# Head-gate sums taken by ScalarE's exponential, row 0's part transfers on three queues, the zero comparison on VectorE, and a new instruction order

## The chip, the cores and the metric

The kernel runs on all 8 cores of one Trainium2 chip. Every core computes the same program on its own share of the batch: 4 of the 32 rows, and no core waits for another. A time is the device time, in microseconds (us), of the slowest core. A profiled execution also gives every core's span, from its first to its last instruction, and the clock that TensorE was granted.

## What is computed

32 images of 64x64 give 4 tokens each (a patch convolution and a GELU), 128 text tokens are put behind them, and the 132 tokens go through a single-head attention and then through the block below, both on normalized input and with a residual:

```python
sx = jnp.einsum('bsh,ndh->bnsd', x, hl_w) + hl_b[None, :, None, :]   # 4 heads, 16 wide
pad = sx == 0
q = jnp.einsum('bnsd,neod->bneso', sx, wq)                            # 4 queries ("experts") a head
k = jnp.einsum('bnsd,nod->bnso', sx, wk)
v = jnp.einsum('bnsd,nod->bnso', sx, wv)
att = softmax(jnp.einsum('bnesd,bntd->bnest', q, k) * d ** 0.5 + causal)
qkv = jnp.where(pad[:, :, None], 0.0, jnp.einsum('bnest,bntd->bnesd', att, v))
...
gs = softmax(out @ gate_w + gate_b)                 # gates over the 4 experts
hn = layernorm(sum_e out[e] * gs[e] + resid, ln_g, ln_b)
hx = relu(where(pm, 0, fx @ fc1_w.T + fc1_b)); hx = where(pm, 0, hx @ fc2_w.T + fc2_b)
fout = layernorm(hx + fx, fnorm_g, fnorm_b)
fg = softmax(fout @ fgate_w.T)                      # one gate a head: the head gates
return fout * fg[..., None]                         # per head
```

## The kernel before, in words

A core's 4 batch rows ("row 0" to "row 3") pass through four stages. There is no scheduler at run time: each engine runs one list of instructions in the order in which the code emits them, and semaphores join the lists. The functions `row1`, `row2`, `row3` and `last_row`, which exist on each engine, give that order by hand (`row0` too, in the kernel before).

- **Front.** Convolution, first normalization, the shared attention for rows (0, 1) and then (2, 3). The image tokens of all rows are a small tile of their own (names with `k_` or `tok_`).
- **Split.** `project(b)` makes q and k of row b in fp32 in PSUM. They are split into three bf16 parts: ScalarE writes the high part (L809), VectorE takes the rest (`take_rest`, L1206), ScalarE writes the middle part (L814), VectorE the low part (L1211). Every part is sent by DMA to several places of two stacks, `qstack` and `kstack`: 6 sends of queries and 6 of keys a row, issued by SP (`send_parts`, L553 and L555) and POOL (`send_keys`).
- **Rows.** `pass1(b, k)` computes row b's scores once, in three pieces, so that VectorE can take row maxima from PSUM (`row_max`, L1218). `split_max` splits the maxima into three bf16 parts `mparts` (L1224 to L1230), PE turns them, ScalarE copies them out (`m_out`), and POOL sends them by DMA into `qstack` for rows 0 to 2 (`send_maxima`). `pass2(b, k)` repeats the scores with the maxima subtracted (four pieces), ScalarE takes the exponential (`exp_main`, L852), `weigh_b` multiplies by the values (L1798), VectorE's `mask_out` (L1245) applies the pad mask `nz`, PE turns the result (`turn_out`, L1814) and ScalarE writes it out (`tile_out`, L866). The last 4 tokens of each row go through small operations of their own (`tail_scores`, `tail_max`, `tail_weigh`, `mask_tail`).
- **Token part.** For four groups of token tiles (g = 0 to 3) a chain of about 23 small steps: expert gates, `mix`, first layernorm (`square1`, `var1`, `deviation1` with a power on POOL at L608, `norm1`), `fxT`, `first` and `hidden`, `second` and `masked`, second layernorm, `head_gates`, `hexp`, `result`. The table `C_PLAN` gives each step of each group a number: the whole part is the point at which a call `token_part(point)` emits it, the fraction its order among the others of that point.

`keep_warm(n)` issues n matmuls of 128x512 on constants into an unused bank (L1503). `WARM`, `C_WARM` and `FILL1` say how many stand at which place.

The mask `nz` is `sx == 0` for all rows, computed by POOL (L674) between `send_keys(3)` and `send_maxima(0)`. The head gates of a group take four steps: VectorE's logits and maxima, ScalarE's exponential `hexp` (L896), VectorE's sum (L1386) and its reciprocal (L1388), and then the product that is the result (L1396).

Of the kernel before, what the change touches and what calls it, by code (L numbers as in the profile page):

```python
# [75 lines left out]
POOL_KEYS = (2, 3, 4, 5)  # L76
POOL_QUERIES = {0: (3, 5)}
SENDS = 2 * PAIRS - len(POOL_KEYS)
# [8 lines left out]
    "gates": (11.976, 15.994, 17.41, 18.103),  # L87
    "gexp": (13.967, 16.0, 17.383, 20.963),
    "mix": (15.97, 17.41, 18.027, 20.96),
    "square1": (15.976, 19.07, 20.924, 21.086),  # L90
    "var1": (15.97, 17.437, 20.924, 21.143),
    "deviation1": (16.03, 20.71, 20.964, 26.26),
    "norm1": (17.407, 18.063, 21.083, 26.197),
    "turn1": (19.07, 20.961, 24.111, 26.915),
    "fxT": (19.133, 18.03, 24.09, 27.127),
    "nonzero": (19.103, 20.927, 21.209, 26.23),
    "first": (19.103, 21.179, 26.263, 27.693),
    "hidden": (18.06, 21.086, 26.194, 26.939),
    "second": (20.68, 24.114, 26.933, 27.696),
    "masked": (18.106, 24.117, 26.227, 27.005),  # L100
    "center2": (24.147, 26.909, 27.66, 28.736),
    "square2": (24.126, 26.82, 27.663, 28.773),
    "var2": (24.144, 26.23, 26.936, 28.767),
    "deviation2": (26.82, 26.883, 26.945, 27.63),
    "head_gates": (26.2, 26.96, 27.157, 28.797),
    "affine": (26.88, 26.972, 27.603, 27.669),
    "hexp": (26.96, 28.767, 28.797, 28.803),
    "result": (26.883, 27.633, 28.773, 28.797),
# [38 lines left out]

class Marks:
# [15 lines left out]
V8 = Marks("sum inv r res")  # L164
# [36 lines left out]
def fusion_kernel(nc, x, txt, tokw, ca, c128, c64, fc, masks, out):  # L201
    ctx = ExitStack()
    with ctx:
# [151 lines left out]
        hsum = sb("hsum", [P, GT])  # L355
# [126 lines left out]
        stack_in = [sem(f"s_stack_in{b}") for b in range(B)]  # L482
        keys_in = [sem(f"s_keys_in{b}") for b in range(B)]
# [50 lines left out]
        def _(sp):  # L534
# [48 lines left out]
        def _(pool):  # L583
# [100 lines left out]
        def _(act):  # L684
# [1429 lines left out]
```

## Time and profile before

| | us |
|---|---|
| three executions, median | 98.02 |
| their lowest and highest | 97.81, 98.82 |
| the profiled execution | 98.96 |
| its span, on its slowest core (core 0) | 97.2 |
| what lies around the span | 1.76 |
| spans of cores 1 to 7 | 94.9 to 95.2 |
| busy on core 0: PE, DVE, ACT, POOL | 82.8, 63.8, 39.6, 34.1 |

A line of the trace gives, in us from the start of the span, when an instruction began and how long it ran; L numbers are lines of the kernel before. DVE is VectorE, ACT ScalarE, POOL GpSimd, PE TensorE, PEld its weight load, and SP the engine that issues most DMAs.

### The profile page before, as it was taken

What the parts mean: (1) busy time and instruction counts of PE and PEld (TensorE: products, weight loads), DVE (VectorE), ACT (ScalarE), POOL (GpSimd) and SP (SyncE); (2) the same over time, 40 slices, a digit from 0 to 9 for tenths busy, and PEclk for the clock granted to TensorE, in tenths of its full rate; (3) what the DMA queues carried; (4) which work ended last, traced back from release to release, by engine and by line L of the source; (5) the groups of instructions that cost most, each with busy time, mean ns of one, the idle gap of its engine ahead of it and who ended that gap; (6) DMA issues with size and microseconds to landing.
All of it is one profiled execution on the core that took longest, in us unless ns stands there. A gap on an engine that the chain in (4) does not pass through costs nothing.

```text
span 97.2 us, 1823 instructions; the slowest of 8 cores (94.9 to 97.2 us)
## 1 busy us (share of the span) xinstructions
PE 82.8 (85%) x613; PEld 47.9 (49%) x613; DVE 63.8 (66%) x233; ACT 39.6 (41%) x115; POOL 34.1 (35%) x68
## 2 busy tenths in 40 slices
PE   5999669799889999994779999999997969999500
PEld 1337245376348677662414566656436534655200
DVE  5840674927910727399886782499789999646762
ACT  0602751630335377702247448446755241330310
POOL 7200424000500899893202601000310604559760
PEclk9999999999999999999985999999999999955555
DMA  2967810000000167533333200000000000000001
GB/s 18 309 146 69 290 40 0 0 7 0 0 3 0 49 150 107 115 75 82 93 91 86 70 1 1 9 7 0 0 0 0 3 0 0 0 0 14 0 20 29
DMA packets 6811, 4.57 MB, mean 47 GB/s; under 512 B 2220, under 2 KB 6505, under 8 KB 6802
## 3 DMA queue, kind: packets, MB, share of 16 engines
q1 hardware_dynamic: 5554, 3.39, 15.7%
q10 hardware_dynamic: 576, 0.62, 2.3%
q0 software_dynamic: 672, 0.44, 2.0%
q8 instruction: 5, 0.08, 0.3%
q14 instruction: 4, 0.03, 0.2%
HBM read 2.11 MB, written 0.14 MB: 23 GB/s over the span
## 4 chain that ended last, share of the span: by engine, by line
PE 52%; DVE 26%; ACT 9%; issue 5%; DMA 3%; POOL 2%; DVEq 0%; POOLq 0%
PE bank L1503 10%; PE bank L1760 5%; PE bank L1766 4%; PE bank L1798 3%; DMA qstack<-mpartsT 3%; PE bank L1814 3%; PE bank L1876 2%; ACT probs L717 2%; DVE rest L1206 2%; DVE om L1314 2%; DVE mx L1218 2%; PE bank L1736 2%; PE bank L1899 2%; DVE parts L1211 2%; ACT parts L814 2%
## 5 line engine op out<-in xcount | busy, mean ns | idle before, releaser
L1503 PE MATMUL bank<-idle 128*128 128x512 bf16 x71 | 21.3, 431 | 1.2 <-DVE idle L991 1.2
L608 POOL TENSOR_TENSOR rs<-var,half_neg 128x4 f32<-128x4 f32 (+1 forms) x8 | 9.3, 1172 | 20.5 <-DVE var L1326 18.5
L852 ACT ACTIVATE pT<-bank 128x512 f32<-128x512 f32 x16 | 9.4, 587 | 5.4 <-PE bank L1766 5.1
L1503 PEld LDWEIGHTS bank<-idle 128*128 128x128 bf16 x71 | 6.9, 108 | 9.2 <-issue 4.0
L640 POOL DMA_DIRECT2D kstack<-parts x16 | 8.4, 531 | 6.0 <-ACT parts L809 5.4
L608 POOL TENSOR_TENSOR rstd<-var,half_neg 128x4 f32<-128x4 f32 x4 | 4.1, 1024 | 17.1 <-DVE var L1014 10.1
L1218 DVE TENSOR_REDUCE mx<-bank 128x4 f32<-128x512 f32 (+1 forms) x12 | 7.9, 681 | 0.4 <-PE bank L1740 0.4
L1760 PE MATMUL bank<-masks_sb 128*128 128x512 bf16 x16 | 6.6, 411 | 0.8 <-DMA qstack<-mpartsT 0.8
L1766 PE MATMUL bank<-qstack,kstack 99*128 99x512 bf16 (+1 forms) x16 | 6.6, 414 | 0.0
L1206 DVE TENSOR_TENSOR rest<-bank,parts 128x396 f32<-128x396 f32 x4 | 2.3, 568 | 6.0 <-ACT parts L809 6.0
L665 POOL DMA_DIRECT2D qstack<-mpartsT x3 | 1.8, 615 | 12.3 <-ACT mpartsT L845 12.3
L1736 PE MATMUL bank<-kstack,qstack 96*128 96x64 bf16 (+1 forms) x64 | 5.0, 214 | 0.5 <-DVE mx L1218 0.5
L1736 PEld LDWEIGHTS bank<-kstack,qstack 96*128 96x128 bf16 x64 | 3.8, 105 | 2.7 <-DVE mx L1218 0.9
L1814 PEld LDWEIGHTS bank<-k,u_sb 128*128 128x128 f32 x32 | 4.3, 197 | 0.4 <-DVE u_sb L1241 0.2
L1814 PE MATMUL bank<-k,u_sb 128*128 128x84 f32 x32 | 4.4, 279 | 0.0
L1740 PE MATMUL bank<-masks_sb 128*128 128x256 bf16 (+1 forms) x12 | 3.9, 328 | 0.0
L1211 DVE TENSOR_TENSOR parts<-rest,parts 128x396 bf16<-128x396 f32 x4 | 2.3, 571 | 2.4 <-ACT parts L814 2.4
L717 ACT ACTIVATE probs<-bank,nmax 128x132 f32<-128x132 f32 x8 | 2.3, 371 | 3.6 <-DVE nmax L1024 3.6
L814 ACT ACTIVATE parts<-rest 128x396 bf16<-128x396 f32 x4 | 2.1, 533 | 2.6 <-DVE rest L1206 2.6
L1798 PE MATMUL bank<-pT,va 128*32 128x512 f32 x24 | 3.2, 604 | 0.0
L1899 PE MATMUL bank<-w,zT 64*128 64x80 f32 x10 | 2.9, 405 | 0.4 <-DVE zT L1352 0.4
L1876 PE MATMUL bank<-hT,fc_sb 65*64 65x128 f32 (+1 forms) x8 | 2.5, 399 | 0.8 <-DVE hT L1346 0.8
(251 smaller groups left out, 184.1 us busy)
## 6 DMA issues: line engine op xcount, KB each, us to landing
qstack<-parts SPq DMA_DIRECT2D x22, 66.0 KB, 2.7
k<-in_c SPq DMA_DIRECT2D x1, 522.5 KB
masks_f<-in_masks SPq DMA_DIRECT2D x1, 264.0 KB, 4.9
kstack<-parts POOLq DMA_DIRECT2D x16, 16.5 KB, 3.4
text<-in_txt ACTq DMA_DIRECT2D x2, 128.0 KB, 5.3
tokw_sb<-in_tokw ACTq DMA_DIRECT2D x1, 224.0 KB, 3.5
tokw_sb<-in_tokw SPq DMA_DIRECT2D x1, 192.0 KB, 3.9
kA<-in_ca SPq DMA_DIRECT2D x1, 136.0 KB, 5.7
```

The lines of the kernel that those rows point to most:

```text
L608: return pool.tensor_tensor(rs, var, half_neg[0:rows, 0:n], ALU.pow)
L640: pool.dma_start(kstack[b][in_stack(i)], parts[b][0:P:2, part, QH:PCOLS]).then_inc(keys_in[b], 16)
L852: act.activation(pT[b % 2][:, n, :], banks[2 + n % 2][:, :], ACT.Exp).then_inc(s_ex, 1)
L1218: dve.tensor_reduce(dst, banks[k % 2][:, :].rearrange("p (a t) -> p a t", t=keys), axis=AX, op=ALU.max).then_inc(s_p1_free, 1)
L1503: pe.matmul(bank[:, :], idle[:, 0:P], idle[:], start=True, stop=True)
L1736: pe.matmul(bank[:, i * keys:(i + 1) * keys], qstack[b][0:ROWS, n, cols], kstack[b][0:ROWS, n, 0:keys], start=(i == 0), stop=False)
L1760: pe.matmul(bank[:, :], ident_bf, mask_cols, start=True, stop=False)
L1766: pe.matmul(bank[:, :].rearrange("p (h q) -> p h q", h=NE // 2), kstack[b][0:rows, n, 0:MAIN], by_half(b, n, rows), start=False, stop=True ...
L1798: mm = pe.matmul(banks[4][HP * n:HP * (n + 1), :], va[:, b, n, :], pT[b % 2][:, n, :], start=True, stop=True)
L1814: mm = pe.matmul(bank[0:rows, e * OC:(e + 1) * OC], src, c("wo")[:, e * OC:(e + 1) * OC], start=True, stop=True)
L1876: pe.matmul(c_bank(g)[0:D, 0:n], fc_sb[:, D:2 * D], hT[:, g, 0:n], start=True, stop=True).then_inc(s_fc2, 1)
L1899: mm = pe.matmul(dst, zT[g][:, cols], w2[:], start=False, stop=(t == size(g) - 1 or not early(g)))
```

## The change

- **Head gates.** `hexp` gives ScalarE's exponential an accumulator output `hsum[g]`, one small tile a group; VectorE's separate sum over 4 heads goes.
- **Zero comparison.** `nz` is computed by VectorE (`nonzero_heads`), between `take_rest(1)` and `low(0)`, no longer by POOL.
- **Row 0's transfers.** Its 12 sends go from SP (6), POOL (4) and ACT (2). Before they went from SP (6) and POOL (6). Rows 1 to 3 keep 8 on SP and 4 on POOL.
- **Order.** All engines' lists are rearranged, by hand and by `C_PLAN`; the numbers of idle matmuls change.

```diff
-POOL_KEYS = (2, 3, 4, 5)
-POOL_QUERIES = {0: (3, 5)}
+POOL_KEYS = ((2, 3, 5), (2, 3, 4, 5), (2, 3, 4, 5), (2, 3, 4, 5))
+POOL_QUERIES = ((4,), (), (), ())
+ACT_QUERIES = {0: (5,)}
+ACT_KEYS = {0: (0,)}
...
-    "var1": (15.97, 17.437, 20.924, 21.143),
+    "var1": (13.937, 19.076, 20.958, 21.056),
...
-C_WARM = {('turn1', 0): 3, ('turn1', 1): 8, ('second', 2): 2}
+C_WARM = {('turn1', 0): 4, ('turn1', 1): 9}
...
-FILL1 = {(0, 0): 2, (1, 1): 2, (2, 0): 1}
+FILL1 = {(1, 1): 1}
...
-WARM = {'text_norm': 5, 'text_norm2': 0, 'inputs': 18, 'text_keys': 1, 'token_norm': 1, 'token_queries': 2, 'probs': 2, 'ones': 2, 'token_probs': 0, 'attended': 8, 'norm2': 3, 'heads': 2, 'parts': 8, 'shared_token_probs': 0, 'tail': 0, 'maxima': 1}
+WARM = {'text_norm': 5, 'text_norm2': 1, 'inputs': 15, 'text_keys': 0, 'token_norm': 0, 'token_queries': 1, 'probs': 3, 'ones': 4, 'token_probs': 3, 'attended': 9, 'norm2': 0, 'heads': 0, 'parts': 7, 'shared_token_probs': 3, 'tail': 3, 'maxima': 0}
...
             send_keys(0)
+            send_keys(1)
             gather4(1)
-            send_keys(1)
             send_keys(2)
+            send_maxima(0)
             send_keys(3)
-            pool.wait_ge(s_hlc, 1)
-            pool.wait_ge(s_kag, KAG.at(0, "sx"))
-            pool.tensor_scalar(nz[:].rearrange("p b t -> p (b t)"), sxT[:, 0:B * S], 0.0, 0.0, ALU.is_equal, ALU.is_equal).then_inc(s_nz, 1)
-            send_maxima(0)
             send_maxima(1)
...
-                    ex = act.activation(hg[g][:, t], hg[g][:, t], ACT.Exp, bias=hm[g][:, t:t + 1])
+                    ex = act.activation(hg[g][:, t], hg[g][:, t], ACT.Exp, bias=hm[g][:, t:t + 1], accum_out=hsum[g][:, t:t + 1])
...
-            split(0)
+
+            high(0)
+            mid(0)
+            high(1)
+            send_stack(0, 1)
+            mid(1)
             exps(1)
-            split(1)
-            split(2)
+            high(2)
             values_out()
+            probs_turned(1)
+            mid(2)
...
+                dve.tensor_scalar(nz[:].rearrange("p b t -> p (b t)"), sxT[:, 0:B * S], 0.0, 0.0, ALU.is_equal, ALU.is_equal).then_inc(s_nz, 1)
...
-                dve.tensor_reduce(hsum[:, 0:n], hg[g][:, 0:n], axis=AX, op=ALU.add).then_inc(s_v8, 1)
-                need("sum")
-                dve.reciprocal(hinv[:, 0:n], hsum[:, 0:n]).then_inc(s_v8, 1)
+                if g > 0:
+                    dve.wait_ge(s_v8, V8.all(g))
+                dve.reciprocal(hinv[:, 0:n], hsum[g][:, 0:n]).then_inc(s_v8, 1)
...
             def row2():
 
+                norm2(1)
+                tok_norm2(1)
+                mask_tail(1)
                 row_max(2, 0)
-                norm2(1)
+                mask_out(0)
                 row_max(2, 1)
-                mask_tail(1)
-                tok_norm2(1)
-                mask_out(0)
```

VectorE in the split stage, before. `rest` and `parts` are the two VectorE steps of the split, with the row's number behind the name; `nmax` is the maximum of the second shared attention, `k_max` and `k_q` belong to its image tokens, `mx0` are row 0's maxima.

```order
L1206 TENSOR_TENSOR rest0<-bank0,parts0 128x396
L1211 TENSOR_TENSOR parts0<-rest0,parts0 128x396
L1024 TENSOR_REDUCE nmax<-bank2 128x2
L1024 TENSOR_REDUCE nmax<-bank3 128x2
L1206 TENSOR_TENSOR rest1<-bank4,parts1 128x396
L1211 TENSOR_TENSOR parts1<-rest1,parts1 128x396
L1206 TENSOR_TENSOR rest2<-bank0,parts2 128x396
L1211 TENSOR_TENSOR parts2<-rest2,parts2 128x396
L1114 TENSOR_REDUCE k_max<-bank6 16x1
L1118 TENSOR_TENSOR k_q<-kA,k_p 16x16
L1206 TENSOR_TENSOR rest3<-bank4,parts3 128x396
L1211 TENSOR_TENSOR parts3<-rest3,parts3 128x396
```

The same place of VectorE's list, after (line numbers are those of the changed kernel).

```order
L1232 TENSOR_TENSOR rest0<-bank0,parts0 128x396
L1044 TENSOR_REDUCE nmax<-bank2 128x2
L1044 TENSOR_REDUCE nmax<-bank3 128x2
L1232 TENSOR_TENSOR rest1<-bank4,parts1 128x396
L1227 TENSOR_SCALAR nz<-sxT 128x528
L1237 TENSOR_TENSOR parts0<-rest0,parts0 128x396
L1237 TENSOR_TENSOR parts1<-rest1,parts1 128x396
L1232 TENSOR_TENSOR rest2<-bank0,parts2 128x396
L1134 TENSOR_REDUCE k_max<-bank6 16x1
L1237 TENSOR_TENSOR parts2<-rest2,parts2 128x396
L1244 TENSOR_REDUCE mx0<-bank0 128x8
L1232 TENSOR_TENSOR rest3<-bank4,parts3 128x396
```

The low parts of rows 0 and 1 moved behind `rest1` and the comparison, and row 0's first maximum moved ahead of row 3's split.

VectorE at the start of row 2, before. `xn2` and `k_xn2r` end the second normalization of rows 2 and 3, `mx2` are row 2's maxima, `u_tail` is `mask_tail`, `u_sb0` is `mask_out(0)`.

```order
L1047 TENSOR_REDUCE var2<-sq2 128x4
L1138 TENSOR_REDUCE k_var2<-k_sq2 16x1
L1218 TENSOR_REDUCE mx2<-bank0 128x8
L1051 TENSOR_TENSOR xn2<-xc2,rstd2 128x256
L1218 TENSOR_REDUCE mx2<-bank1 128x4
L1254 TENSOR_TENSOR u_tail<-bank7,nz 128x2x4x2
L1143 TENSOR_TENSOR k_xn2r<-k_xc2,k_rs2 16x128
L1245 TENSOR_TENSOR u_sb0<-bank4,nz 128x512
```

The same place, after.

```order
L1067 TENSOR_REDUCE var2<-sq2 128x4
L1158 TENSOR_REDUCE k_var2<-k_sq2 16x1
L1071 TENSOR_TENSOR xn2<-xc2,rstd2 128x256
L1163 TENSOR_TENSOR k_xn2r<-k_xc2,k_rs2 16x128
L1280 TENSOR_TENSOR u_tail<-bank7,nz 128x2x4x2
L1244 TENSOR_REDUCE mx2<-bank0 128x8
L1271 TENSOR_TENSOR u_sb0<-bank4,nz 128x512
L1244 TENSOR_REDUCE mx2<-bank1 128x4
```

Row 2's first maximum moved behind the two normalizations and `mask_tail(1)`.

PE at the end of the rows, before. `pT0` holds row 2's exponentials here, so the line with `pT0,va` is `weigh_b(2)`; the lines with `mpartsT3` are in `pass2(3, 0)` and `pass2(3, 1)`.

```order
L1760 MATMUL bank2<-masks_sb 128x512
L1764 MATMUL bank2<-mpartsT3,masks_sb 128x128 x4
L1766 MATMUL bank2<-qstack3,kstack3 128x512
L1760 MATMUL bank3<-masks_sb 128x512
L1764 MATMUL bank3<-mpartsT3,masks_sb 128x128 x4
L1766 MATMUL bank3<-qstack3,kstack3 128x512
L1798 MATMUL bank4<-pT0,va 32x512 x4
```

The same place, after.

```order
L1823 MATMUL bank4<-pT0,va 32x512 x4
L1785 MATMUL bank2<-masks_sb 128x512
L1789 MATMUL bank2<-mpartsT3,masks_sb 128x128 x4
L1791 MATMUL bank2<-qstack3,kstack3 128x512
L1785 MATMUL bank3<-masks_sb 128x512
L1789 MATMUL bank3<-mpartsT3,masks_sb 128x128 x4
L1791 MATMUL bank3<-qstack3,kstack3 128x512
```

`weigh_b(2)` moved ahead of the first two pieces of `pass2(3)`.

## Rows read from the trace of the kernel before

**Rows 1.** Spans of the first two cores, with their mean granted clock.

```profile
core 0: 97.2 us, clock 0.918
core 1: 95.2 us, clock 0.946
```

**Rows 2.** Core 0's stretches: busy us of PE, PEld, DVE, ACT, POOL, granted clock, DMA.

```profile
50.00:55.00 5.00, 5.00 (x33) 1.89 (x31) 3.67 (x14) 3.61 (x11) 2.01 (x3) 0.66 0.36 91
85.00:90.00 5.00, 5.00 (x17) 2.85 (x17) 2.82 (x18) 1.15 (x4) 3.82 (x5) 0.50 0.03 7
```

**Rows 3.** The same columns for core 1.

```profile
50.00:55.00 5.00, 4.84 (x55) 2.42 (x54) 4.19 (x15) 3.53 (x11) 2.16 (x3) 1.00 0.32 82
```

**Rows 4.** Core 0's chain of waits: start, us, what.

```profile
1.18 6.45 PE bank L1503 x18
...
49.07 0.39 PE bank L1760
...
86.98 0.97 PE bank L1503 x2
```

**Rows 5.** Core 0's timeline of the start: start, us, engine, line, operation, idle before.

```profile
1.19 0.42 SPq L537 DMA_DIRECT2D tokw_sb<-in_tokw  x1
...
6.18 0.75 PEld L1503 LDWEIGHTS bank<-idle 128*128 128x128 bf16 x4 [0.17 <-issue]
```

**Rows 6.** DMA issues: KB, us to landing.

```profile
tokw_sb<-in_tokw SPq DMA_DIRECT2D x1, 192.0 KB, 3.9
qstack<-parts SPq DMA_DIRECT2D x22, 66.0 KB, 2.7
```

**Rows 7.** Core 0's timeline of the split stage.

```profile
35.34 0.57 DVE L1206 TENSOR_TENSOR rest<-bank,parts 128x396 f32<-128x396 f32 x1 [1.28 <-ACT parts L809]
36.84 1.24 SPq L553 DMA_DIRECT2D qstack<-parts  x2
38.71 0.57 ACT L727 ACTIVATE probsT<-bank 128x512 f32<-128x512 f32 x1
42.52 2.02 POOL L674 TENSOR_SCALAR nz<-sxT 128x528 f32<-128x528 f32 x1
43.62 0.95 DVE L1224 CAST mparts<-mx 128x16 bf16<-128x16 f32 x1
45.02 0.17 DVE L1230 TENSOR_TENSOR mparts<-mrest,mparts 128x16 bf16<-128x16 f32 x1
```

**Rows 8.** Groups of one line and shape: busy us, mean ns | idle before.

```profile
L1218 DVE TENSOR_REDUCE mx<-bank 128x4 f32<-128x512 f32 x8 | 5.4, 680 | 0.0
L814 ACT ACTIVATE parts<-rest 128x396 bf16<-128x396 f32 x4 | 2.1, 533 | 2.6 <-DVE rest L1206 2.6
L1188 DVE CAST masks_sb<-masks_f 128x528 bf16<-128x528 f32 x1 | 0.4, 417 | 0.0
```

**Rows 9.** Core 1's timeline, DVE, from row 0's maxima to row 2's.

```profile
45.14 0.17 DVE L1230 TENSOR_TENSOR mparts<-mrest,mparts 128x16 bf16<-128x16 f32 x1
52.91 0.20 DVE L1138 TENSOR_REDUCE k_var<-k_sq 16x1 f32<-16x65 f32 x1
53.04 0.67 DVE L1218 TENSOR_REDUCE mx<-bank 128x8 f32<-128x512 f32 x1
54.16 0.43 DVE L1051 TENSOR_TENSOR xn<-xc,rstd 128x256 f32<-128x256 f32 x1 [0.45 <-POOL rstd L608]
```

**Rows 10.** Core 1's timeline, the end of row 3, four engines.

```profile
66.89 0.58 ACT L852 ACTIVATE pT<-bank 128x512 f32<-128x512 f32 x1
68.61 1.03 POOL L608 TENSOR_TENSOR rs<-var,half_neg 128x4 f32<-128x4 f32 x1 [8.78 <-DVE var L1326]
69.13 1.07 PE L1798 MATMUL bank<-pT,va 128*32 128x512 f32 x8
77.40 0.27 DVE L1346 SCALAR_TENSOR_TENSOR hT<-bank,fx_nz 64x128 f32<-64x128 f32 x1
```

**Rows 11.** Core 0's timeline, the last head gates.

```profile
94.47 0.16 DVE L1386 TENSOR_REDUCE hsum<-hg 128x1 f32<-128x4 f32 x1 [0.36 <-ACT hg L896]
```

More of the change, by code:

```diff
@@ L86 @@
 C_PLAN = {
[L87 to L90, printed above, removed]
-    "var1": (15.97, 17.437, 20.924, 21.143),
[L92 to L108, printed above, removed]
@@ L109 @@
-    "send": (24.126, 26.942, 26.191, 28.8)}
-C_WARM = {('turn1', 0): 3, ('turn1', 1): 8, ('second', 2): 2}
+    "gates": (11.976, 15.994, 17.437, 18.103),
+    "gexp": (13.967, 16.0, 19.106, 20.931),
+    "mix": (15.97, 17.41, 19.13, 20.961),
+    "square1": (12.006, 19.07, 18.076, 20.934),
+    "var1": (13.937, 19.076, 20.958, 21.056),
+    "deviation1": (18.043, 20.954, 20.964, 26.26),
+    "norm1": (17.407, 18.073, 20.964, 24.108),
+    "turn1": (19.1, 20.961, 21.209, 26.939),
+    "fxT": (19.109, 18.076, 24.144, 26.939),
@@ new lines @@
+    "nonzero": (19.103, 20.934, 24.177, 26.23),
+    "first": (20.957, 21.086, 26.161, 27.693),
+    "hidden": (18.06, 21.11, 24.18, 26.913),
+    "second": (20.961, 24.117, 26.912, 27.696),
+    "masked": (18.106, 21.179, 26.227, 27.005),
+    "center2": (24.147, 26.82, 26.972, 28.706),
+    "square2": (26.823, 26.909, 27.035, 28.773),
+    "var2": (24.147, 26.23, 26.942, 28.767),
+    "deviation2": (26.82, 26.883, 26.945, 27.633),
+    "head_gates": (26.2, 26.975, 27.157, 28.797),
+    "affine": (26.88, 26.99, 27.603, 27.669),
@@ L163 @@
 V7 = Marks("hp yn hr max")
-V8 = Marks("sum inv r res")
+V8 = Marks("inv r res")
 M4 = Marks("high rest mid low")
@@ L354, in fusion_kernel @@
         hm = [sb(f"hm{g}", [P, GT]) for g in range(CGROUPS)]
-        hsum = sb("hsum", [P, GT])
+        hsum = [sb(f"hsum{g}", [P, GT]) for g in range(CGROUPS)]
         hinv = sb("hinv", [P, GT])
@@ L814, in mid, with send_stack @@
                 act.activation(parts[b][:, 1, :], rest[b][:], ACT.Copy).then_inc(s_mid, 1)
+            def send_stack(b, part):
+                act.wait_ge((s_high, s_mid, s_low)[part], b + 1)
+                for i in ACT_QUERIES.get(b, ()):
+                    if Q_PART[i] == part:
+                        act.dma_start(qstack[b][in_stack(i)], parts[b][:, part, 0:QH]).then_inc(s_act_in, 16)
+                for i in ACT_KEYS.get(b, ()):
+                    if K_PART[i] == part:
+                        act.dma_start(kstack[b][in_stack(i)], parts[b][0:P:2, part, QH:PCOLS]).then_inc(s_act_in, 16)
             def exp_tail(b):
@@ L965, in last_row @@
                 token_part(18)
-            def split(b):
-                high(b)
-                mid(b)
-            split(0)
+            high(0)
[3 more added lines that the diff above has]
+            mid(1)
             exps(1)
-            split(1)
-            split(2)
+            high(2)
             values_out()
+            probs_turned(1)
+            mid(2)
             probs_turned4(1)
-            probs_turned(1)
+            high(3)
             tok_probs(1)
-            split(3)
-            row0()
+            mid(3)
+            tok_turned(1)
+            tail_queries(0)
+            m_out(0)
+            exp_tail(0)
             row1()
@@ L1174, in _ @@
             tok_variance()
+            tok_norm()
             center1(1)
-            tok_norm()
             tok_keys()
@@ L1476, in residuals @@
                 dve.tensor_copy(om[0:RT, 1, :, NE], banks[6][0:RT, P + D:2 * P]).then_inc(s_resid, 1)
-            def split(b):
-                take_rest(b)
-                low(b)
-            split(0)
+            take_rest(0)
             maxima(1)
-            split(1)
-            split(2)
-            tok_max(1)
+            take_rest(1)
+            nonzero_heads()
+            low(0)
+            low(1)
+            take_rest(2)
+            tok_max(1)
+            low(2)
+            row_max(0, 0)
+            take_rest(3)
+            row_max(0, 1)
+            low(3)
             tok_blocks(1)
-            split(3)
-            row0()
+            row_max(0, 2)
+            split_max(0)
+            add_h1(1)
+            tail_max(0)
             row1()
```

174 lines of the change are left out of this document (88 added, 86 removed).

## The prediction, as written before the changed kernel ran

> **What bounds the kernel now.** I read the cores first. The profiled execution took 98.96 us, 97.2 of them on core 0; core 1 ran the same program in 95.2 [rows 1]. The stretches say where core 0 lost: from 50 to 55 us its granted clock was 0.66 of full speed, core 1's 1.00 [rows 2, 3]. The full and the halved level are 2.4 and 1.2 GHz, so core 0 spent about two thirds of this stretch at the lower one. That is a loss of 2.0 us of span that this program can have or not have; core 1 is the kernel without it, 95.2 + 1.76 around the span = **96.96**. The median of the three runs, 98.02, lies 1.06 above that and 0.94 below the profiled execution, and the lowest, 97.81, is 0.85 above it: some core loses in every execution shown. From 85 us on the clock is 0.50 in any case [rows 2].
>
> The chain of waits then shows three kinds of time. At its start and near its end stand idle matmuls, 6.45 us for 18 and 0.97 for two [rows 4]: there PE's list itself is the path. In the split stage the path goes through VectorE: parts, maxima, the split of the maxima, and a DMA to `pass2`'s first matmul at 49.07 [rows 4, 7]. In the token part VectorE, POOL's powers and PE take turns, with POOL at 1.03 us for a power even of a small tile [rows 10].
>
> **The change part by part.** The base is core 1's 96.96; I add the terms to it.
>
> *Front.* The idle matmuls at the start go from 18 to 15. The last of them run at the short spacing: four weight loads from 6.18 on in 0.75 [rows 5], about 0.21 each. The convolution behind them needs transfers of which the last is issued at 1.19 [rows 5] and takes 3.9 [rows 6], so it lies in place by 5.2, ahead of 1.18 + 6.45 - 0.64 = 6.99. So the removal counts in full: **-0.64**. Its bounds are 0 (something else of the front is late by as much) and -0.64. The other fills of the front change by one or two each way, 0.22 apiece, beside waits for VectorE and POOL; I cost these at 0.
>
> *Split.* VectorE's list gets the comparison, and loses the order row by row. The comparison costs 0.42 there by the cast of 128x528 [rows 8]; 0.2 (a short step) and POOL's 2.02 [rows 7] are the bounds. It stands where VectorE was idle for 1.28 us ahead of `rest1` or, in the new order, ahead of row 0's low part, so it is hidden [rows 7]; uncovered it would cost those 0.42. ScalarE issues two sends between `high(1)` and `mid(1)`: SP's two in a row took 1.24 [rows 7], so about 1.25 on ScalarE, which then waits for PE's values in any case (`values_out` now stands behind `project(2)` and seven idle matmuls, to about 36.9 by my count of PE's list). I cost them at 0, at most 1.25.
>
> The end of this stage is `split_max(0)`. After: ScalarE copies `probsT` from about 38.1 (38.71 before [rows 7]; one idle matmul fewer and less ahead of the transposes), 0.57, then `mid(2)`, 0.53 [rows 8]: 39.2. From there VectorE has no wait left: `low(2)` 0.57, three maxima at 0.68, `rest3` 0.57, `low(3)` 0.57, `k_q` 0.17, and the split of the maxima, four short steps of 0.17 with gaps, 0.74: 4.66, so 43.9 instead of 45.2. Of these 1.3 us, 0.78 are one row: the cast at 43.62 took 0.95 where the short steps behind it take 0.17, and it ended at 44.57, when POOL's comparison did (42.52 + 2.02 = 44.54) [rows 7]. Without the comparison on POOL this wait goes.
>
> The Trainium skill says in "SBUF — State Buffer", section "SBUF: two separate sides", that GpSimd and VectorE share one pair of ports as an exclusive lock, and in the same section that a VectorE copy in a two-port mode keeps GpSimd from writing the descriptors of the DMAs that it issues. The first half is what the cast's row agrees with. The second half speaks against the change: the comparison on VectorE may now hold POOL's sends of row 1 back, by at most the comparison's own 0.42 as an estimate from the cast's row; no run here shows this, and the sum by it would be 0 to 0.42 longer.
>
> *What becomes of it in row 2.* On core 1 VectorE ran from the end of `split_max(0)`, 45.31, to the end of `k_var`, 53.11, 7.8 in all, and then took row 2's first maximum at 53.04 while POOL made the powers; `xn` came at 54.16 after a wait of 0.45 for POOL [rows 9]. After the change the same set of steps ends 1.1 to 1.5 earlier, at 51.6 to 52.1. But now both normalizations and `mask_tail(1)` stand ahead of that maximum: VectorE waits some 1.03 for the first power [rows 10], and `mask_tail(1)` waits for PE's `tail_weigh(1)`, which follows `weigh_b(0)`. So the maximum begins at about 54.0 and `pass1(2, 2)` about 0.2 later than on core 1. The split's gain is given back here: **+0.2**, and +0.4 more at `split_max(2)`, which now has `mask_out(0)` and the tails ahead of it, of which I take half, since row 3's maxima do not wait for it: together **+0.4**. Bounds: -1.4 (all of it carried through) and +0.6.
>
> *Rows 3 and the token part.* `var1(0)` moves behind the gates of group 1, and its power of 1.03 on POOL [rows 10] now begins about 0.5 later, while `norm1(0)` stays right behind `mask_out(2)` and waits for it: +0.5. `mask_tail(3)` stands behind the start of group 0's steps less well covered and `var1(1)` ahead of `mix(2)`: +0.2. I take **+0.7** for `hidden(0)`, which was at 77.40 [rows 10]; bounds 0 and +1.4, since `weigh_b(2)`, moved ahead of two pieces of `pass2(3)`, can end up to 1.8 us earlier and give `mask_out(2)` sooner.
>
> *End.* The two idle matmuls behind `second(2)` go: 0.97 of the chain on core 0, at the halved clock [rows 2, 4], of which I take 0.85, since the last group's first layernorm must be there by then. The sum over heads goes: 0.16 with its start [rows 11], 0.18 as a step of the last group and 0.08 in the group before it, where it stands in the chain: -0.25. What ScalarE adds for the accumulator no row shows; I take 0 and bound it by 0 and one more 0.30 a step. **-1.1**; bounds -0.2 and -1.3.
>
> Sum: 96.96 - 0.64 + 0.4 + 0.7 - 1.1 = 96.3. The clock's loss is what decides about the rest. In the new order PE's list is fuller from 42 to 50 us (row 0's maxima no longer wait, `pass1(1, 2)` moves ahead of the tails, three fills in place of none behind `pass2(0, 3)`), which is the stretch ahead of core 0's fall; so I take it as not lost on most executions, with a small share left: **96.5**.
>
> The page "DMA: Bandwidth & Descriptors", section "Issuing engines are not separate DMA queues", of the Trainium skill says that DMAs from several engines end up on the same 16 DMA engines and that only the issue time is saved. Here the three queues would then save issue time only: SP's row 0 has six sends before and after, and by that rule this edit alone is worth 0.
>
> **The rivals.**
>
> *The clock still falls on some core.* For: it did in all four executions shown, as the times say, and PE still has idle stretches between its fills. Against: seven of eight cores of the profiled execution did not show it. It gives 96.3 plus 0.7 to 2.0: 97.0 to 98.3, and with the upper bounds of row 2 up to 98.8. I name 97.8.
>
> *PE waits where it had cover, and the clock goes with it: slower.* `weigh_b(2)` needs row 2's last exponential. Before, that ran at 66.89 to 67.47 and `weigh_b(2)` began at 69.13, with two pieces of `pass2(3)` between [rows 10], 1.8 us of cover. Now `weigh_b(2)` stands ahead of them, and ScalarE has `tail_probs(3)`, `tile_out(1)` and `m_out(3)` ahead of the exponential, some 1.3 us that partly stood behind it. PE then waits; by itself that costs less than the 1.8 us, but a wait in a dense stretch is what may take the clock, at 2.0 us as on core 0. The price: 96.3 + 0.8 (the wait, and `pass2(3)` behind it) + 1.8 to 3.0 (clock there, and earlier on another core): 98.9 to 100.1, I name 99.4. It decides once the exponential ends over 1 us after PE stands at `weigh_b(2)`.
>
> *The split's gain is carried through.* If `mask_tail(1)` and the powers are ready when VectorE comes to them, row 2 begins 1.1 us earlier and the rows follow: 96.3 - 1.1 = 95.2. Against: POOL's 1.03 lies bare in VectorE's list.
>
> *The transfers decide.* Three queues land row 0's stacks at other times, and `pass1(0, 0)` waits for the last; SP's sends take 2.7 to land [rows 6]. Row 1's sends of POOL now stand ahead of its other work. If the stacks come late by the length of one send, 0.6, this reaches `split_max(0)`, but the split's slack at row 2 takes it up: inside the first range.
>
> **How the numbers follow.** A run of this kernel can tell about 1% (0.98 us) from no change. The forecast (95.6 to 97.0) has 0.54, the clock's fall (97.0 to 98.8) 0.24, the slower case 0.12, the gain carried through 0.08, others 0.02. Over 1% faster means under 97.04: 0.54 + 0.08 = 0.62. Within 1%, up to 99.0: the clock's case and a little of the slower one, 0.26. Slower: 0.12. The range takes in the carried gain at its lower end and the clock's fall at its upper: 95.0 to 98.7. The forecast's own range is 95.6 to 97.0.
>
> **What would show it.** Right: the start's idle matmuls end at about 7.0; the first cast of `split_max(0)` takes 0.17 and its last step ends near 43.9; VectorE waits about 1 us for POOL ahead of `xn2` at row 2; no core shows a clock under 0.9 between 45 and 60 us; the last group has no step between `hexp` and the reciprocal. Wrong: a core with a fallen clock in the rows, PE waiting at `weigh_b(2)` for `exp_main`, or the first `pass1` waiting for a send.

## The result, and the profile after

| | before | changed |
|---|---|---|
| median, four executions each, us | 97.99 | 103.0 |
| lowest and highest | 97.81, 98.82 | 102.09, 103.9 |
| profiled execution | 98.96 | 102.09 |
| its spans | 94.9 to 97.2 | 95.2 to 100.2 |

The ratio is 1.0405, with an interval of 1.0304 to 1.0506: 4% slower, far outside the range of 95.0 to 98.7. The ratios here and below leave out executions marked as slow (of the changed kernel those of 103.84 and 103.9), the medians hold all of them.

The spans and granted clocks of the changed kernel answer to [rows 1]: the cores with the lower clock have the longer spans, and one core of eight, core 2, is undisturbed.

```profile
core 0: 97.1 us, clock 0.890
core 1: 99.0 us, clock 0.876
core 2: 95.2 us, clock 0.945
core 3: 97.3 us, clock 0.891
core 4: 100.2 us, clock 0.863
```

Stretches of the slowest core, with the columns of [rows 2] (the third number from the end is the granted clock). The clock is at its lower level of 1.2 GHz in two places: in the front, from 14.7 us here, and in the split stage and row 1, from 42.0 to 55.7 us.

```profile
10.00:15.00 5.00, 3.03 (x19) 2.20 (x21) 3.26 (x12) 1.53 (x5) 1.70 (x3) 0.97 0.36 101
15.00:20.00 5.00, 5.00 (x28) 3.11 (x28) 3.12 (x12) 2.69 (x9) 0.63 (x2) 0.69 0.02 3
35.00:40.00 5.00, 3.48 (x31) 2.63 (x32) 1.45 (x4) 3.30 (x10) 3.65 (x9) 1.00 0.64 100
40.00:45.00 5.00, 4.78 (x33) 3.09 (x32) 3.74 (x11) 0.53 (x1) 0.17 (x1) 0.70 0.39 95
45.00:50.00 5.00, 4.47 (x38) 3.10 (x38) 2.77 (x8) 1.21 (x5) 2.60 (x5) 0.50 0.41 100
50.00:55.00 5.00, 4.49 (x33) 1.55 (x31) 3.59 (x16) 2.32 (x7) 0.50 (x1) 0.50 0.28 74
```

Read in stretches of 1 us, seven cores fall between 10 and 22 us (all but core 2), five between 42 and 56 (cores 1, 3, 4, 6, 7). In the kernel before it was one core, from 50 to 54 [rows 2]. I call it a fall when the clock of such a stretch is under 0.97 ahead of 80 us; from some point between 81 and 91 us on every core of every kernel here runs at the lower level.

What precedes the first fall stands in PE's waits from 8.5 to 15 us (total us, times, longest): on core 4, two lines of the changed kernel,

```profile
PE bank L1547 <- DVE xn L1038: 1.3, 1, 1.3
PE bank L1672 <- DVE k_xnT L1106: 0.5, 1, 0.5
```

and the same wait for the first normalized text `xn` on core 4 of the kernel before, which has no wait for `k_xnT` there.

```profile
PE bank L1524 <- DVE xn L1018: 0.9, 1, 0.9
```

What precedes the second fall stands in core 2's chain of waits: `low(0)`, now behind `rest1` and the comparison, then SP's queue, then a send that lands 4.6 us after its issue, then `pass1(0,0)`.

```profile
33.12 0.42 DVE nz L1227
33.55 0.49 DVE parts L1237
...
34.05 0.55 SPq L567
...
34.64 4.60 DMA kstack<-parts
...
39.59 0.39 PE bank L1761 x8
```

PE's waits from 30 to 50 us on the same core (total us, times, longest) put 1.5 us there. In the kernel before, PE did not wait at that place: it came to `pass1(0,0)` later, with two idle matmuls ahead of it.

```profile
PE bank L1761 <- DMA kstack<-parts: 1.5, 1, 1.5
PE bank L1848 <- ACT qtail L861: 0.5, 1, 0.5
```

The wait for the send is there on all eight cores, 0.9 to 1.6 us, and five of them fall; cores 2 and 5, with 1.5 and 1.6, do not. So the wait alone does not decide which core falls. The kernel before has a wait of 1.3 at 44 us, for the parts of row 0's maxima, on all eight cores, and one of them falls.

Core 2's VectorE answers to [rows 7, 9, 10].

```profile
33.12 0.42 DVE L1227 TENSOR_SCALAR nz<-sxT 128x528 f32<-128x528 f32 x1
43.31 0.17 DVE L1250 CAST mparts<-mx 128x16 bf16<-128x16 f32 x1
43.94 0.17 DVE L1256 TENSOR_TENSOR mparts<-mrest,mparts 128x16 bf16<-128x16 f32 x1
52.81 0.43 DVE L1071 TENSOR_TENSOR xn<-xc,rstd 128x256 f32<-128x256 f32 x1 [0.94 <-POOL rstd L622]
53.74 0.68 DVE L1244 TENSOR_REDUCE mx<-bank 128x8 f32<-128x512 f32 x1
77.26 0.27 DVE L1372 SCALAR_TENSOR_TENSOR hT<-bank,fx_nz 64x128 f32<-64x128 f32 x1
```

The comparison takes 0.42 and the cast 0.17; `split_max(0)` ends at 44.11; VectorE waits 0.94 for the power; row 2's first maximum begins at 53.74. These four are as forecast. The end is not: the core ends where core 1 ended before, at 95.2, where the forecast's 96.3 less 1.76 around the span needs 94.5.

The last head gates on core 2, ScalarE and VectorE, answer to [rows 11]. The accumulator is an instruction of its own on ScalarE.

```profile
92.29 0.30 ACT L919 ACTIVATE hg<-hg,hm 128x4 f32<-128x4 f32 x1 [2.54 <-DVE hm L1403]
92.49 0.19 ACT L919 ACTIVATION_READ_ACCUMULATOR hg<-hg,hm 128x1 f32 x1
92.71 0.16 DVE L1414 RECIPROCAL hinv<-hsum 128x1 f32<-128x1 f32 x1 [0.46 <-ACT hg L919]
```

### The profile page after: what moved, and what is told of

It is laid out like the page before. It is cut to its first block, busy times and chain, and to the rows that moved or that the text cites. A ratio compares the mean times of both kernels' runs of the same rounds, so it can differ in the third digit from the quotient of the medians.

```text
span 100.2 us, 1816 instructions; the slowest of 8 cores (95.2 to 100.2 us)
## 1 busy us (share of the span) xinstructions
PE 83.8 (84%) x604; PEld 50.1 (50%) x610; DVE 63.7 (64%) x230; ACT 40.1 (40%) x120; POOL 30.8 (31%) x65
## 4 chain that ended last, share of the span: by engine, by line
PE 50%; DVE 26%; POOL 9%; issue 5%; DMA 5%; ACT 2%; SPq 1%; ACTq 0%; DVEq 0%; POOLq 0%
PE bank L1526 10%; POOL rs L622 6%; DMA kstack<-parts 5%; PE bank L1761 4%; PE bank L1785 4%; PE bank L1791 3%; DVE om L1340 3%; PE bank L1591 2%; PE bank L1765 2%; PE bank L1823 2%; PE bank L1568 2%; DVE y L1346 2%; PE bank L1839 2%; PE bank L1536 2%; PE bank L1588 1%
## 5 line engine op out<-in xcount | busy, mean ns | idle before, releaser
L1526 PE MATMUL bank<-idle 128*128 128x512 bf16 x62 | 18.7, 439 | 1.8 <-DVE idle L1011 1.2
L654 POOL DMA_DIRECT2D kstack<-parts x15 | 7.9, 529 | 7.2 <-ACT parts L820 5.1
L1791 PE MATMUL bank<-qstack,kstack 99*128 99x512 bf16 (+1 forms) x16 | 7.1, 446 | 0.0
L1761 PE MATMUL bank<-kstack,qstack 96*128 96x64 bf16 (+1 forms) x64 | 5.6, 229 | 1.8 <-DMA kstack<-parts 1.5
L1785 PE MATMUL bank<-masks_sb 128*128 128x512 bf16 x16 | 7.1, 442 | 0.0
L1765 PE MATMUL bank<-masks_sb 128*128 128x256 bf16 (+1 forms) x12 | 4.4, 365 | 0.0
L919 ACT ACTIVATE hg<-hg,hm 128x4 f32<-128x4 f32 x5 | 1.5, 292 | 4.4 <-DVE hm L1403 4.4
```

The source lines that it names most:

```text
L1526: pe.matmul(bank[:, :], idle[:, 0:P], idle[:], start=True, stop=True)
L1761: pe.matmul(bank[:, i * keys:(i + 1) * keys], qstack[b][0:ROWS, n, cols], kstack[b][0:ROWS, n, 0:keys], start=(i == 0), stop=False)
L1765: pe.matmul(late, ident_bf, mask, start=False, stop=True).then_inc(s_p1, 1)
L1785: pe.matmul(bank[:, :], ident_bf, mask_cols, start=True, stop=False)
L1791: pe.matmul(bank[:, :].rearrange("p (h q) -> p h q", h=NE // 2), kstack[b][0:rows, n, 0:MAIN], by_half(b, n, rows), start=False, stop=True ...
```

## The experiments

Each ratio is to the kernel before on the same chip; none is on record for e3. "Falls" are those of the profiled execution, and their number varies from one execution to the next.

| run | cores that fall at 10 to 22 us | at 40 to 56 us | median, us | ratio and interval |
|---|---|---|---|---|
| before | 0 | 1 | 97.99 | |
| changed | 7 | 5 | 103.0 | 1.0405 (1.0304 to 1.0506) |
| e1_inputs18 | 1 | 2 | 101.06 | 1.0284 (1.0203 to 1.0365) |
| e2_stack_fills | 6 | 0 | 99.85 | 1.0160 (1.0095 to 1.0225) |
| e3_both | 4 | 0 | 100.01 | |
| e4_low_first | 4 | 3 | 101.92 | 1.0370 (1.0292 to 1.0449) |
| e5_front_fills | 1 | 0 | 100.26 | 1.0195 (1.0132 to 1.0258) |
| e6_front_all | 0 | 0 | 98.21 | 0.9986 (0.9950 to 1.0022) |
| e7_before_accum | 0 | 1 | 98.68 | 1.0020 (0.9982 to 1.0057) |
| e8_before_nz | 0 | 3 | 97.30 | 0.9882 (0.9830 to 0.9933) |
| f1_row2_before | 0 | 0 | 97.84 | 0.9994 (0.9965 to 1.0022) |
| f2_nz_accum_fill | 0 | 0 | 97.11 | 0.9857 (0.9793 to 0.9921) |
| f3_nz_inputs15 | 0 | 0 | 96.68 | 0.9785 (0.9716 to 0.9854) |
| f4_sends_before | 6 | 0 | 99.83 | 1.0173 (1.0107 to 1.0240) |
| g1_three_queues | 0 | 0 | 96.56 | 0.9797 (0.9715 to 0.9878) |
| g2_best | 0 | 0 | 97.05 | 0.9805 (0.9714 to 0.9897) |
| g3_sends_front | 0 | 0 | 98.89 | 1.0003 (0.9939 to 1.0067) |
| g4_rows_before | 0 | 0 | 97.47 | 0.9886 (0.9814 to 0.9957) |

My theory after the result (A): PE's idle time brings the clock down at two places, in the front and at `pass1(0,0)`. The rivals: the transfers or ports cost the time themselves (C), or the front's other fills or its order do it (B).

**e1, e2, e3: give PE work at either place, and at both.**

```diff
-'inputs': 15
+'inputs': 18            (e1, e3)
-FILL1 = {(1, 1): 1}
+FILL1 = {(0, 0): 8, (1, 1): 1}   (e2, e3)
```

> The changed kernel with 18 idle matmuls at the start in place of 15, nothing else. Theory A (TensorE's clock falls at two places: in the front, from 11 us, where three idle matmuls went, and in the split stage, from 42 us, behind PE's wait of 1.5 us for row 0's stacks): no core's clock falls between 10 and 22 us, the falls from 42 us on stay on about five of eight cores, time 101.5 to 104. Rival B (the front's falls come from the other fills that went between 10 and 16 us): the front's falls stay on one to three cores, time 102.5 to 104.5.

> The changed kernel with eight idle matmuls ahead of pass1(0,0), where PE waits 1.5 us for row 0's last send; nothing else. Theory A (the clock falls because PE stands idle there): no core falls between 40 and 56 us, the front's falls stay, slowest span 97.0 to 97.5, time 98.7 to 99.3. Rival C (the transfers or the ports themselves cost the time, the clock is beside it): time stays at 102 to 104.

> The changed kernel with both: 18 idle matmuls at the start and eight ahead of pass1(0,0). Theory A: all cores like the one undisturbed core of the changed kernel (95.2) plus 0.64 of the start, 95.2 to 95.9, time 96.9 to 97.7. Rival B: one to three cores still fall in the front, time 98.5 to 99.5. Rival C: 102 to 104.

Eight idle matmuls in the wait take every fall of the split stage away, and the ratio from 1.04 to 1.016 (99.85, a little over theory A's 98.7 to 99.3): rival C falls. On e2's core 1 the front is at half the clock still, the split stage at full.

```profile
15.00:20.00 5.00, 4.86 (x21) 2.68 (x20) 3.15 (x12) 1.76 (x7) 1.21 (x2) 0.50 0.00 0
40.00:45.00 5.00, 5.00 (x44) 3.40 (x43) 2.77 (x5) 2.27 (x6) 1.02 (x2) 1.00 0.42 100
45.00:50.00 5.00, 4.05 (x44) 2.20 (x42) 4.51 (x15) 1.26 (x6) 2.30 (x5) 1.00 0.37 94
```

With the three idle matmuls back at the start one core falls in the front in e1, where seven did, but four in e3, whose front is the same. Theory A said none: these three are not what the front's falls hang on, or not alone. Theory A's times were missed with it, 101.06 in e1 (101.5 to 104) and 100.01 in e3 (96.9 to 97.7).

**e4 and f4: is it the order of `low(0)`, or the sends?** e4 puts `low(0)` ahead of `rest1`; f4 leaves the order and gives row 0's sends back.

```diff
             take_rest(0)
+            low(0)                      (e4)
             maxima(1)
...
-            low(0)                      (e4)
...
-POOL_KEYS = ((2, 3, 5), ...             (f4)
+POOL_KEYS = ((2, 3, 4, 5), ...          (f4)
-POOL_QUERIES = ((4,), (), (), ())       (f4)
+POOL_QUERIES = ((3, 5), (), (), ())     (f4)
-ACT_QUERIES = {0: (5,)}; ACT_KEYS = {0: (0,)}   (f4)
+ACT_QUERIES = {}; ACT_KEYS = {}         (f4)
```

> The changed kernel with VectorE's low part of row 0 back ahead of rest1 and the zero comparison, so that SP's last send of row 0 is issued about 0.6 us earlier; no fills added. Theory A: PE's wait at pass1(0,0) falls from 1.5 to 0.5 to 1.0 us, fewer cores fall from 42 us on, time 99 to 102. Rival C: the wait falls likewise and the time falls by those 0.6 us alone, 102 to 103. Rival D (the wait comes from the load on the DMA engines, not from the late issue): the wait stays at 1.5, time 102 to 104.

> The changed kernel with row 0's sends as in the kernel before (six on SP, six on POOL, none on ScalarE); no fills added. Theory A (the three queues save issue time, the landing is set by the 16 DMA engines): PE's wait at pass1(0,0) stays at 1.2 to 1.8 us, time 101.5 to 104 as the changed kernel. Rival G (the third queue brings the stacks earlier): the wait grows to 2.1 or more, time 102 to 105. Rival H (the new split of the sends delays them): the wait falls under 1.0, time 99 to 101.

In e4 the wait stays at 1.3 to 1.6 on all eight cores (rival D's forecast), and three of them fall. The chain of core 3 says why: SP issues one send after the other, 0.6 us each, and comes to the last key of row 0 at 33.86, when `low(0)` has long been done; the send takes 4.89 to land.

```profile
33.86 4.89 DMA kstack<-parts
...
39.10 0.39 PE bank L1761 x8
```

In f4 PE's wait at `pass1(0,0)` is gone, and every fall of the split stage with it (rival H; theory A said that it would stay, G that it would grow). PE waits now for POOL, 0.9, ahead of that (core 3, 30 to 50 us):

```profile
PE bank L1575 <- POOL probs L617: 0.9, 1, 0.9
PE bank L1848 <- ACT qtail L861: 0.5, 1, 0.5
```

**e5, e6, g3: the front's fills, its order, and the sends.** e5 gives the front all its numbers of idle matmuls back, e6 its order on all engines too (both keep the eight of e2). g3 has front and sends as before, and none of the eight.

```diff
-'text_norm2': 1, 'inputs': 15, 'text_keys': 0, 'token_norm': 0, ...   (e5, e6, g3)
+'text_norm2': 0, 'inputs': 18, 'text_keys': 1, 'token_norm': 1, ...   (e5, e6, g3)
...
+            center1(1)         (e6, g3; likewise the front's other moves)
             tok_norm()
-            center1(1)
```

> The changed kernel with eight idle matmuls ahead of pass1(0,0) and all numbers of idle matmuls of the front as in the kernel before; the front's new order stays. Theory A (the front's falls of the clock come from the idle matmuls that went): no fall between 10 and 22 us on any core, spans 94.8 to 95.8, time 97.3 to 98.2. Theory B (they come from the front's new order): one to four cores fall there by 1.7 us or more, time 98.8 to 101.

> As the run with the front's idle matmuls, and the front's order as in the kernel before too, on all engines; from the split stage on it is the changed kernel with eight idle matmuls ahead of pass1(0,0). Theory A and B: no falls between 10 and 56 us, spans 94.6 to 95.6, time 97.2 to 98.1, that is no measurable difference from the kernel before. Rival C (the new order behind the front costs clock on its own): one or more cores fall behind 40 us, time over 98.8.

> The changed kernel with the front (order and idle matmuls) and row 0's sends as in the kernel before, and no idle matmuls ahead of pass1(0,0). Theory A (front and sends together are all of the loss against the kernel before): no fall between 10 and 56 us on any core, time 97.3 to 98.2. Rival C (the rest of the new order falls too): two or more cores fall behind 40 us, time over 98.8.

e5 has one core falling at 12 us, three at 28 to 33 and two at 80 to 84: the front's new order costs clock even with the idle matmuls of before. e6 has none; its ratio of 0.9986 says that front and split stage together are the whole 4%. g3 says the same without the added fills, though its median of 98.89 missed the forecast of 97.3 to 98.2: in six of its eleven executions some core ends after 97.0 to 98.0 us at a lowered clock, as in eleven of the seventeen of the kernel before on that chip.

PE's wait for the first `xn` follows the front's order. It is at most 0.9 on every core of the eleven kernels here with the old order (with 18 or 15 idle matmuls at the start), and none of their 88 cores falls at 10 to 22 us. In the seven with the new order it is 0.7 to 1.3, 1.1 on most cores, and 29 of 56 cores fall. So the front's order is shown as the cause there; that it works through this wait is not shown, as no run fills it.

**e7 and e8: the two small parts alone, on the kernel before.**

```diff
+... bias=hm[g][:, t:t + 1], accum_out=hsum[g][:, t:t + 1])                  (e7)
-dve.tensor_reduce(hsum[:, 0:n], hg[g][:, 0:n], axis=AX, op=ALU.add)         (e7)
             maxima(1)
+            dve.tensor_scalar(nz[:]..., sxT[:, 0:B * S], 0.0, 0.0, ...)     (e8)
             split(1)
```

> The kernel before with the head gates' sums taken by ScalarE's exponential alone. Theory A: VectorE's sums go (0.15 each and the start of a step), ScalarE's exponential stays at 0.29, the last group ends 0.2 earlier, time 97.7 to 98.0 with the kernel before at 98.0. Rival C (the accumulator costs ScalarE as much as VectorE saves): exponential 0.45 to 0.6, time 97.9 to 98.2.

> The kernel before with the zero comparison on VectorE alone, ahead of rest1, where VectorE waits 1.3 us. Theory A: the comparison takes 0.42 and is hidden, the first cast of split_max(0) falls from 0.95 to 0.17, split_max(0) ends 0.8 earlier and row 2's first maximum, which waits for nothing else, 0.4 to 0.8 earlier; time 97.2 to 98.0. Rival C (the gain is given back in row 2): time 97.8 to 98.2. Rival D (the clock falls as PE's waits move): 99 to 100.

The sums change nothing that can be measured. ScalarE's exponential stays at 0.29, the read of the accumulator adds 0.19, and from the start of the last exponential to the start of the reciprocal it is 0.42 (91.78 to 92.20 on core 0) where it was 0.52 on core 0 before: 0.1 us. The median of 98.68 missed theory A's 97.7 to 98.0.

The comparison alone makes the kernel 1.2% faster. Core 0 of e8, VectorE:

```profile
31.19 0.57 DVE L1203 TENSOR_TENSOR rest<-bank,parts 128x396 f32<-128x396 f32 x1 [4.55 <-ACT parts L806]
...
33.53 0.48 DVE L1484 TENSOR_SCALAR nz<-sxT 128x528 f32<-128x528 f32 x1
...
43.18 0.17 DVE L1221 CAST mparts<-mx 128x16 bf16<-128x16 f32 x1
...
51.52 0.67 DVE L1215 TENSOR_REDUCE mx<-bank 128x8 f32<-128x512 f32 x1
...
91.65 0.28 DVE L1393 SCALAR_TENSOR_TENSOR res<-fo_h,hinv,h1c 128x64 f32<-128x64 f32 x1
```

From the first `rest` to row 2's first maximum it is 20.33 us (51.52 - 31.19), to the last result 60.46. On core 1 before these were 21.29 and 61.20 (31.75 to 53.04 and to 92.95): the 0.78 of the cast comes through to the end, nearly whole (0.74).

**f1 and g4: where the changed kernel loses that gain.** Its undisturbed spans in e6 are 94.8 to 96.4, those of e8 93.5 to 95.0. f1 gives VectorE's order of row 2 back to e6, g4 everything from row 1 on.

```diff
             def row2():
-                norm2(1)
-                tok_norm2(1)
-                mask_tail(1)
                 row_max(2, 0)
-                mask_out(0)
+                norm2(1)
                 row_max(2, 1)
+                mask_tail(1)
+                tok_norm2(1)
+                mask_out(0)
...
```

> The changed kernel with the front as before and eight idle matmuls ahead of pass1(0,0) (e6_front_all), and besides VectorE's order of row 2 as in the kernel before: row 2's first maximum ahead of norm2(1), tok_norm2(1) and mask_tail(1). Theory A (the split's gain is given back by that order alone): the maximum begins 1.0 to 1.4 earlier against the first rest than in e6_front_all (22.7 there), spans without a fall 94.0 to 95.2, time 97.0 to 97.7 with the kernel before at 98.1. Rival E (it is given back further on in any case, in rows 3 and the token part): the maximum comes earlier, the last result does not, time 97.9 to 98.4.

> The front as before, the split stage as in the changed kernel with eight idle matmuls ahead of pass1(0,0), and from row 1 on everything as before: the order of rows 1 to 3 and of the last row on all engines, the table of the token part and its idle matmuls. Theory E (the 0.8 that the comparison's move gains is lost in the new order of row 2, row 3 and the token part): spans without a fall 93.5 to 95.0, as in e8_before_nz, time 96.8 to 97.6. Rival I (it is lost in the new order of the split stage itself): spans 94.8 to 96.2 as in e6_front_all, time 97.8 to 98.3.

In f1 (core 0) row 2's first maximum comes 20.81 after the first `rest`, 1.9 earlier than in e6 (22.71). Of this 0.3 is left at `hidden(0)`, 45.9 against 46.2, and at the last result, 61.7 against 62.0 on cores whose clock lasts past 85 us (2, 5 and 7 of f1, 0 and 4 of e6), and in the ratios nothing that can be measured: rival E. The order of row 2 does delay that maximum, but something behind it is late by almost as much. In g4 (core 1) the first cast already comes 12.28 after the first `rest` (43.47 - 31.19), against 11.99 in e8, row 1's first maximum 14.79 against 14.25, row 2's 21.15 against 20.33, and the last result 61.41 against 60.46.

```profile
31.19 0.57 DVE L1233 TENSOR_TENSOR rest<-bank,parts 128x396 f32<-128x396 f32 x1 [4.55 <-ACT parts L820]
...
43.47 0.17 DVE L1251 CAST mparts<-mx 128x16 bf16<-128x16 f32 x1
...
45.98 0.69 DVE L1245 TENSOR_REDUCE mx<-bank 128x8 f32<-128x512 f32 x1 [0.17 <-PE bank L1766]
```

On six other cores of g4 the last result comes at 61.2, and its time of 97.47 is still in theory E's range. So of the 1.55 that e6's last result is later than e8's, some 0.8 is lost up to row 2 by the new split stage (with its added idle matmuls and three queues), rival I, and some 0.8 in the new order behind it. g3 and f4, with row 0's sends as before and none of the eight idle matmuls, have the last result at 61.6 (core 4 of g3, core 3 of f4): about half of the split stage's 0.8 goes with these. Which moves cost the rest was not tried.

**f2, f3, g2, g1: what is worth having.** All are the kernel before with e8's comparison. f2 adds the accumulated sums and two idle matmuls in PE's wait for row 0's maxima; f3 takes three idle matmuls from the start; g2 has all of it; g1 is g2 with row 0's sends on three queues.

```diff
-'maxima': 1        (f2, g1, g2)
+'maxima': 3
-'inputs': 18       (f3, g1, g2)
+'inputs': 15
+            high(1); send_stack(0, 1); mid(1)      (g1, in place of split(1))
```

> The kernel before with the zero comparison on VectorE and the head gates' sums on ScalarE, and three idle matmuls in place of one ahead of tok_weigh(1), in PE's wait for row 0's maxima. Theory A (what is left over 96 in e8_before_nz are falls of the clock behind PE's waits between 42 and 50 us): fewer than three of eight cores fall there, time 96.4 to 97.2. Rival (the fills do not bear on it): 97.2 to 97.9, as e8_before_nz or a little over.

> The kernel before with the zero comparison on VectorE, and 15 idle matmuls at the start in place of 18; nothing else. Theory A (the three idle matmuls buy 0.64 of the start and cost the clock in the front): spans without a fall 0.6 less than in e8_before_nz (93.5 to 95.0 there), but cores fall between 10 and 22 us, time 98 to 100. Rival F (the front's falls need the new fills and order as well): no falls there, time 96.5 to 97.0.

> The kernel before with the zero comparison on VectorE, the head gates' sums on ScalarE, 15 idle matmuls at the start and three ahead of tok_weigh(1); sends and order as before. The three gains add: 0.8 of the comparison, 0.64 of the start, 0 to 0.2 of the sums: spans 92.8 to 94.5, time 95.6 to 96.5. If the front's or the split's clock falls come back with the shorter start: 97 to 98.5.

> The kernel before with the zero comparison on VectorE, the head gates' sums on ScalarE, 15 idle matmuls at the start and three ahead of tok_weigh(1) (the kernel of g2_best), and besides row 0's sends on three queues as in the changed kernel, ScalarE's two between high(1) and mid(1). Theory A (the new split of the sends brings the last stack later, and PE's wait for it brings the clock down): PE waits 0.3 to 1.2 us for a send at pass1(0,0), two to six of eight cores fall between 40 and 52 us, time 98 to 100. Rival F (it does so only together with the new order of the split stage): no wait over 0.2, time as g2_best within 0.4.

f3 has the lowest ratio, 0.9785: about 2% shorter than the kernel before. Its core 4 has the full clock through the front and ends after 92.9 us; its slowest cores, 0 and 2, end after 95.2, as the clock's last fall comes at 81 to 82 us on them and at 86 on core 4.

```profile
10.00:15.00 5.00, 3.74 (x24) 2.02 (x21) 3.18 (x13) 2.46 (x6) 1.58 (x3) 1.00 0.52 158
15.00:20.00 5.00, 4.47 (x30) 2.89 (x31) 3.14 (x13) 2.57 (x8) 0.85 (x2) 1.00 0.01 3
```

So three idle matmuls fewer cost no clock by themselves (rival F). What they win is less sure: f3's and e8's intervals touch, and the first `rest` comes 0.3 earlier, at 30.9 against 31.2 on the average of eight cores. The intervals of f2, g1, g2 and f3 overlap; the sums and the two extra idle matmuls are not shown to be worth anything, and g2's 97.05 missed the forecast of 95.6 to 96.5, in which the three gains add.

In g1 PE does not wait at `pass1(0,0)` (38.35 on core 0, 38.34 in g2), and no core falls in it: rival F. It stands 0.6 to 1.0 later, at `pass1(1,0)` (cores 0, 2 and 4), which g2's core 0 does not show.

```profile
38.35 0.40 PE L1766 MATMUL bank<-kstack,qstack 96*128 96x64 bf16 x8
...
44.38 0.39 PE L1766 MATMUL bank<-kstack,qstack 96*128 96x64 bf16 x8 [0.57 <-issue]
```

So alone the three queues hold up neither `pass1(0,0)` nor the clock; with the changed kernel's order, in which PE comes to `pass1(0,0)` earlier and `low(0)` later, they do (f4 against the changed kernel).

## Why the prediction was wrong, by its own steps

- **The base, mis-sized.** I took 1.76 us around the span from one execution and concluded that every execution shown had lost some clock, and that 96.96 was the kernel without. In 23 later executions of the kernel before, the time less the slowest span is 1.8 to 2.8: one with a slowest span of 95.5 took 98.15. So an execution without a fall takes 97.6 to 98.2, and that is the median. This put the whole sum about one us too low.
- **"I take it as not lost on most executions": the step that failed.** I read one fall on one core as an accident that a fuller list would prevent, and priced its return at 0.7 to 2.0. It came at two places, on seven and five cores. I costed each idle matmul that went and each move in the front as time won, or as 0, and none as clock lost. e6 and g3 show that without those two places the changed kernel takes the time of the one before.
- **"The transfers decide": seen, and put inside the range.** I reckoned with stacks late by 0.6 and took it that a slack further on would swallow the delay. PE's wait was 1.5, and its price was the clock (e2, f4), not the delay.
- **The slower rival had the direction and the kind of cause, and the wrong place.** Its wait at `weigh_b(2)` does not show on core 2; PE's wait for a send at `pass1(0,0)` took its part.
- **Front, -0.64: oversized.** The first `rest` begins at 30.82 to 31.75 on the eight cores of the kernel before, so core 2's 31.08 shows nothing. On the average of eight cores it comes at 30.9 to 31.0 in the kernels with 15 idle matmuls and the front's old order (f3, g1, g2) and at 31.2 to 31.5 in those with 18 (before, e7, e8, f2): about 0.4.
- **Split: the cast right, the end partly by luck.** The cast fell from 0.95 to 0.17 and the comparison was hidden. `split_max(0)` ended at 44.11, forecast 43.9, but on a core whose first `rest` was early: from there it is 13.0 on core 2 and was 13.6 on every core before, 0.5 less where 1.3 was forecast. In g3 and f4, with row 0's sends as before, it is 12.7. What the Trainium skill says in "SBUF — State Buffer", "SBUF: two separate sides", of a port pair that one of the two engines holds for a whole instruction agrees with the cast, 0.17 in e8 without POOL's comparison; that VectorE's comparison in turn holds POOL's sends back no run here shows.
- **Row 2, given back: near in size and only part of the cause.** The maximum began at 53.74, forecast 54.0, behind the wait for POOL; f1 shows that undoing it alone wins 0.3.
- **Rows 3 and the token part, +0.7: oversized.** From the first `rest` to `hidden(0)` it is 46.18 on core 2 (77.26 - 31.08) and was 45.65 on core 1: +0.5, where the terms of row 2 and of this part gave +1.1.
- **End, -1.1: wrong.** From `hidden(0)` to the last result it is 15.77 on core 2 and was 15.55 on core 1. The two idle matmuls behind `second(2)` stood in the chain before, but a path as long lay beside them: POOL's two powers, which ended at 88.44 on core 1, end at 88.59 on core 2. With the idle matmuls gone, core 2's chain goes through these:

```profile
85.95 2.64 POOL rs L622 x2
...
90.59 1.06 POOL rs L622
```

- **The price of the three queues, 0: the order was left out.** That several issuing engines save issue time only, as the Trainium skill says in "DMA: Bandwidth & Descriptors", "Issuing engines are not separate DMA queues", no run here tests: in g1 and g2 alike PE waits for no send at `pass1(0,0)`. The edit also changes the order of the sends on SP's own queue, which I did not count; with the changed kernel's order it cost the wait and the falls (f4).

## What to carry to other kernels

An idle matmul in a wait may hold the clock, and one on the path may cost only time: here eight in a wait took five falls away (e2), and three at the start went without one (f3). Before one goes, or the order around it, make that change alone and read the granted clock on every core. A wait that moves onto TensorE ahead of a dense stretch is to be priced at the clock's fall too, on as many cores as can meet it, and not at its own length alone. When a large change is slower, its parts can still hold a gain: here one moved instruction, made alone, was worth more than the whole rearrangement.

## What was not expected of the hardware

The same program shows the fall on some cores and not on others in the same place: of e2's eight cores six fall in the front and two do not, at equal waits in the trace (cores 0, 3 and 5 show the same four). Idle matmuls at one place can also move a fall to another: e5, which differs from e3 in the front's idle matmuls alone, brought falls at 28 to 33 us and, with a rise behind them, at 80 to 84 us, where no other kernel here had one. A ScalarE instruction with an accumulator output is two instructions in the trace, 0.30 and 0.19 us, which is more than VectorE's sum of 0.16; the gain of 0.1 is only the hand-over that goes.
